# A gated feed-forward kernel: its first loads change queues, and its warm-up is shortened

## The edit

Cond's first load moves from the head of SyncE's queue to the head of ScalarE's, and the first x columns move the other way. The k = 1 weights of block 0, so far the last of three weight pieces on ScalarE's queue, are issued from SyncE's queue, between the second x columns and the k = 1 x columns. The warm-up before cond has four matmuls of 512 columns instead of five, and the one after the scale product ends with one matmul of 128 columns instead of two.

```diff
-WARM_LONG, WARM_SHORT, WARM_LAST = 5, 1, 2
+WARM_LONG, WARM_SHORT, WARM_LAST = 4, 1, 1
...
-            sp.dma_start(cond_norm_sb[:, COND_FIRST[0]], cond_norm_t[:, COND_FIRST[0]]).then_inc(cond_loaded[0], 16)
+            sp.dma_start(xt_sb[:, 0, 0, 0:TOK], x_cols[0, :, 0, 0:TOK]).then_inc(xt_first_loaded[0], 16)
             sp.dma_start(cond_norm_sb[:, COND_FIRST[1]], cond_norm_t[:, COND_FIRST[1]]).then_inc(cond_loaded[1], 16)
             sp.dma_start(xt_sb[:, 0, 0, TOK:body_tokens], x_cols[0, :, 0, TOK:body_tokens]).then_inc(xt_first_loaded[1], 16)
+            sp.dma_start(up_sb[:, 0, 1, :], up_t[:, 0, 1, :]).then_inc(up_first_loaded[EXTRA + 1], 16)
             sp.dma_start(xt_sb[:, 0, 1, :], x_cols[0, :, 1, :]).then_inc(xt_loaded, 16)
...
-            act.dma_start(xt_sb[:, 0, 0, 0:TOK], x_cols[0, :, 0, 0:TOK]).then_inc(xt_first_loaded[0], 16)
-            for n, (k, columns) in enumerate(FIRST_PIECES):
+            act.dma_start(cond_norm_sb[:, COND_FIRST[0]], cond_norm_t[:, COND_FIRST[0]]).then_inc(cond_loaded[0], 16)
+            for n, (k, columns) in enumerate(FIRST_PIECES[:EXTRA + 1]):
                 act.dma_start(up_sb[:, 0, k, columns], up_t[:, 0, k, columns]).then_inc(up_first_loaded[n], 16)
```

## The program it belongs to

```python
# x (16, 256, 256), cond (16, 64), norm_w (256, 64), up_w (2048, 256), down_w (256, 1024), all float32
scale = cond @ norm_w.T + 1.0
ms = jnp.mean(x * x, axis=-1, keepdims=True)
h = x * (scale[:, None, :] * jax.lax.rsqrt(ms + EPS))
u = h @ up_w.T
val, gate = jnp.split(u, 2, axis=-1)
h = val * jax.nn.gelu(gate, approximate=False)
hq = act_quant(h)        # per row, to integers of 8 bits and back
wq = weight_quant(down_w)  # to -1, 0, 1 times one scale
return hq @ wq.T + x
```

## The kernel as it stood

| what | value |
|---|---|
| median of 3 runs | 215.47 us (215.09 to 215.56) |
| the profiled execution's own time | 215.43 us |
| its span | 213.6 us |
| PE busy | 209.8 us (98%) |
| PEld busy | 172.0 us (81%) |
| DVE busy | 178.4 us (83%) |
| ACT busy | 143.4 us (67%) |
| POOL busy | 24.4 us (11%) |
| chain that ended last | PE 98% of the span |
| granted clock of TensorE | 1.00 |
| moved by DMA | 31.69 MB, mean 148 GB/s |

### Its profile

How to read it: one execution, slowest core, us unless ns; L and a number is a source line. 1 busy time by engine, 2 the same in 40 slices (tenths; PEclk the granted TensorE clock), 3 DMA queues, 4 the chain that set the end, 5 groups by cost and what they waited for, 6 DMA issues and landing times.

```text
span 213.6 us, 4160 instructions
## 1 busy us (share of the span) xinstructions
PE 209.8 (98%) x1069; PEld 172.0 (81%) x1069; DVE 178.4 (83%) x392; ACT 143.4 (67%) x204; POOL 24.4 (11%) x122
## 2 busy tenths in 40 slices
PE   8999999999999999999999999999999999999994
PEld 3888888788888888888888788888888888878884
DVE  1699999999898939979598877979689795998884
ACT  4369899998657947369476694567753696745631
POOL 1000331002300140001300032000410004000000
PEclk9999999999999999999999999999999999999999
DMA  5992004965496542963449533785229654254565
GB/s 138 364 412 83 2 0 97 287 150 111 98 289 154 152 98 67 253 156 117 98 153 210 141 122 63 252 190 147 62 60 274 151 139 92 69 85 133 175 109 179
DMA packets 75069, 31.69 MB, mean 148 GB/s; under 512 B 64560, under 2 KB 65712, under 8 KB 74928
## 3 DMA queue, kind: packets, MB, share of 16 engines
q1 hardware_dynamic: 74480, 30.88, 54.0%
q10 hardware_dynamic: 576, 0.66, 1.1%
HBM read 19.47 MB, written 12.06 MB: 148 GB/s over the span
## 4 chain that ended last, share of the span: by engine, by line
PE 98%; DVE 0%; issue 0%; POOL 0%; POOLq 0%
PE gate_ps L486 34%; PE val_ps L486 34%; PE y_ps L513 8%; PE gate_ps L431 3%; PE y_ps L431 3%; PE val_ps L431 3%; PE setup_ps L513 2%; PE spare_ps L513 2%; PE setup_ps L486 2%; PE y_ps L418 1%; PE setup_ps L431 1%; PE spare_ps L486 1%; PE spare_ps L431 1%; PE val_ps L599 0%; PE val_ps L584 0%; PE spare_ps L423 0%
## 5 line engine op out<-in xcount | busy, mean ns | idle before, releaser
L617 ACT ACTIVATE gelu<-gate_ps,rs 128x512 f32<-128x512 f32 x58 | 38.8, 676 | 33.4 <-PE gate_ps L486 29.8
L819 DVE TENSOR_TENSOR h<-val_ps,gelu 128x512 f32<-128x512 f32 x57 | 38.8, 680 | 18.1 <-PE val_ps L486 13.3
L626 ACT ACTIVATE h_round<-h,round_bias,quant 128x1024 f32<-128x1024 f32 x28 | 34.9, 1245 | 20.1 <-DVE quant L872 20.0
L486 PE MATMUL val_ps<-up_hi,xs_hi 128*128 128x512 f32 (+1 forms) x108 | 42.7, 395 | 0.0
L486 PE MATMUL gate_ps<-up_hi,xs_hi 128*128 128x512 f32 x108 | 42.0, 389 | 0.0
L486 PE MATMUL gate_ps<-up_hi,xs_lo 128*128 128x512 f32 x108 | 42.0, 389 | 0.0
L486 PE MATMUL gate_ps<-up_lo,xs_hi 128*128 128x512 f32 x108 | 42.0, 389 | 0.0
L486 PE MATMUL val_ps<-up_hi,xs_lo 128*128 128x512 f32 (+1 forms) x108 | 41.9, 388 | 0.0
L486 PE MATMUL val_ps<-up_lo,xs_hi 128*128 128x512 f32 (+1 forms) x108 | 41.9, 388 | 0.0
L636 ACT ACTIVATE h_int<-h_round 128x1024 bf16<-128x1024 f32 x30 | 41.0, 1366 | 0.9
L886 DVE STREAM_TRANSPOSE h_blocks<-h_int 128x512 int32<-128x512 int32 x30 | 33.4, 1112 | 1.3 <-ACT h_int L636 0.9
(11 more groups left out here) (148 smaller groups left out, 251.5 us busy)
## 6 DMA issues: line engine op xcount, KB each, us to landing
block_rows<-h_blocks SPq DMA_DIRECT2D x30, 256.0 KB, 2.2
h_q<-block_rows SPq DMA_DIRECT2D x120, 64.0 KB, 2.6
x_sb<-x_rows SPq DMA_DIRECT2D x8, 512.0 KB, 3.6
xt_sb<-x_cols SPq DMA_DIRECT2D x7, 512.0 KB, 4.6
y_rows<-x_sb SPq DMA_DIRECT2D x14, 256.0 KB, 2.4
up_sb<-up_t SPq DMA_DIRECT2D x3, 512.0 KB, 8.2
down_sb<-down_t SPq DMA_DIRECT2D x1, 1024.0 KB, 11.1
y_rows<-x_sb SPq DMA_DIRECT2D x4, 128.0 KB, 1.8
```

What stands on the lines that cost most here:

```text
L486: mm = nc.tensor.matmul(out[:, 0:columns.stop - columns.start], x_part, up_part[:, n, k, columns], start=(m == 0), stop=(m == len(every) - 1))
L617: nc.scalar.activation(gelu[:, gelu_slot(i, j, c), :], pair(i, j, c)[0][:, :], ACT.Gelu, scale=rs[:, j:j + 1]).then_inc(gelu_ready, 1)
L626: nc.scalar.activation(h_round[:, slot, :], h_of(i, j)[:, 0:FF], ACT.Identity, scale=quant[:, j:j + 1], bias=bias[:, :])\
L819: nc.vector.tensor_tensor(rows[:, columns], pair(i, j, c)[1][:, :], gelu[:, gelu_slot(i, j, c), :], ALU.mult)\
```

## Expected

TensorE, busy 98% of the span, was taken as the bound; gate products starting 0.3 us earlier, about half kept, gave 215.47 - 0.15, about 215.3 us, range 214.7 to 216.0.

## Timing with the edit

Run time stayed within half a per cent, up by 0.49%.

The changed kernel took 216.26 us at the median of 21 runs (215.15 to 218.18), against 215.47 us (214.76 to 215.72, 21 runs) for the kernel before on the same occasion. The ratio is 1.0049, with a 95% interval of 1.0031 to 1.0067: slower by about 0.8 us at the median. The scatter grew as well, from 0.96 us between the fastest and the slowest run to 3.03 us. The profiled execution of the changed kernel was its slowest, 218.18 us with a span of 216.4 us, so its trace shows the loss at its largest, 2.75 us against the profiled execution of before.

A forecast was written before the change was run, and what follows sets the result against it.

The forecast's parts named there:

- TensorE bounds the kernel and that a shift at the start reaches the end: Whole span: TensorE busy 98%, so an earlier start of the real products should come through to the end almost whole.
- cond lands up to 0.3 us earlier at the head of ScalarE's queue: First loads: cond took 2.7 us on SyncE's queue, x columns 2.4 us on ScalarE's; exchanged, cond gains up to 0.3 us.
- the scale product and the gate products start about 0.3 us earlier: Kernel start: earlier cond, with about 0.4 us of warm-up freed before it, starts the gate products 0.3 us earlier.
- the k = 1 columns going out one load later is covered by slack: Block 0 loads: slack of some 0.8 us before the k = 1 gate products should take a delay up to 0.5 us.
- the moment at which the pace doubles stays where it is: Early gate matmuls: with the pace's doubling unmoved, 0.3 us of slow work is worth 0.15 us of fast work.
- the sum -0.15 us: Whole kernel: about half of the 0.3 us earlier start is kept, 215.47 - 0.15, about 215.3 us.
- strongest counter-case: Warm-up or loads: pace doubles 0.5 us or more later, or k = 1 columns over 0.8 us late; 216.0 us, slower 0.20.

## Looking back

### Why the kernel became slower, and why the prediction was wrong

The main cause is the shorter warm-up: with it, TensorE changes to its upper level later in many executions. In the profiled execution of the changed kernel the level changed 13.3 us after the start, in that of the kernel before 6.9 us after it, and this accounts for the whole 2.8 us by which that execution's span was longer: 6.4 us at (0.43 - 0.23) / 0.43 = 0.47 us lost in each are 3.0 us, and the earlier start of the gate products gives 0.2 us back. Three runs part the warm-up from the loads. The new loads with the old warm-up gave a ratio of 1.0005 to the kernel before (0.9993 to 1.0017), the old loads with the short warm-up 1.0030 (1.0009 to 1.0050), and the old loads with a single matmul of 128 columns left out after the scale product 1.0047 (1.0022 to 1.0073).

The table has the profiled execution of every kernel. The warm-up is given as three numbers: matmuls of 512 columns before the scale product, matmuls of 128 columns before it, and matmuls of 128 columns after it, behind one of 512. The moment is read from the distance of the matmuls' starts (0.43 us for 512 columns at 1.2 GHz, 0.23 us at 2.4 GHz); the granted clock reads 1.00 from start to end in all eight profiles and can't show it.

| kernel | level changes near | its own time |
|---|---|---|
| old loads, warm-up 5, 2, 1 | 4.8 us | 214.94 us |
| new loads, warm-up 5, 1, 1 | 5.4 us | 215.25 us |
| new loads, warm-up 5, 1, 2 | 6.0 us | 215.05 us |
| before (5, 1, 2) | 6.9 us | 215.43 us |
| old loads, warm-up 5, 1, 1 | 10.5 us | 216.75 us |
| new loads, warm-up 4, 1, 2 | 10.5 us | 216.88 us |
| old loads, warm-up 4, 1, 1 | 12.3 us | 217.57 us |
| the change (new loads, 4, 1, 1) | 13.3 us | 218.18 us |

From the first row to the last the time grows with the moment, by about 0.4 us per us. The kernel at 5.4 us took longer than the one at 6.0 us, but TensorE also stood still for 0.30 us in it, for a weight piece that came late.

One and the same kernel seems to meet early and late moments: the kernel with the single matmul left out took 215.2 to 215.5 us in three runs and 216.5 to 216.9 us in five. This is read from times, as only one execution of each kernel was traced. The Trainium skill, page "TensorE: Matmul & The Clock Gate", section "Part 1: The HAM clock gate", says that "the default state is throttled, and activity releases the throttle", and that the watch over activity isn't tied to the start of the kernel, so that the release comes at another place from run to run. The traces agree with the first: all eight start at the lower level, 0.43 us from one matmul of 512 columns to the next. The scatter of the changed kernel, 3.03 us where the kernel before has 0.96 us, fits the second.

Why less warm-up brings the change later is argued, not shown. The likeliest reading is that the missing matmuls leave short holes in TensorE's work ahead of the first gate products. In the changed kernel TensorE stood idle for about 0.1 us before the scale product, and in every kernel with one short matmul after it the first gate weights waited 0.4 us where the kernel before shows no such wait. But with the new loads and all five long matmuls, one short one after the scale product, that same wait was there and the level still changed at 5.4 us. Nor do the moments fall in two clean groups: the eight traces show 4.8 to 6.9 us and 10.5 to 13.3 us, but the changed kernel's 21 runs fill the range from 215.15 to 216.89 us with no step over 0.35 us, and at 0.4 us per us its five runs of 216.1 to 216.3 us would lie in between, at 8 to 9 us (an estimate from the first and last rows of the table).

Point by point:

- That TensorE bounds the kernel and that a shift at the start reaches the end: right. Behind the first gate products 202.7 us remain in both kernels.
- That cond lands up to 0.3 us earlier at the head of ScalarE's queue: too much. It took 2.7 us on either queue in the kernels before and after, and over all eight traces 2.5 to 2.7 us on ScalarE's against 2.7 to 2.8 us on SyncE's.
- That the scale product and the gate products start about 0.3 us earlier: right in size (3.48 instead of 3.73 us, 4.73 instead of 5.04 us), but the whole of it came from the warm-up matmul that had held them. With the new loads and the old warm-up the scale product starts at 3.73 us, as before; with the old loads and the short warm-up at 3.51 us.
- That the k = 1 columns going out one load later is covered by slack: right. VectorE's step on them waited for a product of TensorE, not for the load. The new loads do make the second weight piece late: its rounding starts at 5.68 us instead of 4.98, and with the new loads and the old warm-up at 5.24 us. There the kernel lost nothing (ratio 1.0005).
- That the moment at which the pace doubles stays where it is: wrong, and this is the step that failed. It gave the sum -0.15 us where +0.79 us was measured. The prediction had the later doubling only as its strongest counter-case, with a delay of 0.5 us or more for the 0.5 us of warm-up that is gone, 216.0 us, and a chance of 0.20 for slower. The direction of that case is what happened, but its size was not worked out: at 0.47 us lost per us of delay, 0.5 us would cost 0.2 us, and its 216.0 us needs a delay of well over 1 us. The runs show that the loss isn't the length of what was cut: with 0.1 us of warm-up left out the median rose from 215.06 to 216.47 us, and the profiled execution changed level at 10.5 us, against 6.9 us in that of the kernel before.
- That the scale product's weights wait 0.52 us for cond: right as read, but most of it was no idle time to be won. By the profile's matmul row TensorE worked through it in the kernel before (0.40 of the 0.40 us from 3.40 to 3.80 us, and 0.32 after the change); that work on zeros was what the change took away.

Left open: the long matmul left out alone, with the old loads, was not tried; with the new loads and both short matmuls it gave 1.0044 (1.0016 to 1.0072), but there a late weight piece made a hole of its own in the profiled execution. Whether the new loads add to the loss of the short warm-up is not settled either, since the intervals of the two kernels (1.0009 to 1.0050 and 1.0031 to 1.0067) overlap. Nor is it settled whether the hole counts or the amount of warm-up: moving one short matmul from after the scale product to before it, which keeps the amount, gave 1.0021 (0.9992 to 1.0050).

### What to carry to other kernels

Warm-up matmuls ahead of the first real product are not idle time to be trimmed to the landing of the load. Size them a little too long and spend the 0.1 us: here one short matmul fewer cost 0.5%, and by its length giving it up could win 0.1 us at most. Judge such a change by many runs and by their scatter, and read the level from the distance of equal matmuls, since one profile may show an early or a late change. A wait in the weight-load row isn't by itself idle time of the array, as earlier matmuls may cover it; but a busy matmul row doesn't prove that there is no hole of 0.1 us either, because its ends are modelled.

### What the hardware showed that was not expected

One matmul of 128 columns on zeros, 0.1 us long, made the median 1.4 us faster (216.47 us without it, 215.06 us with it, ratio of the means 1.0047 with interval 1.0022 to 1.0073). The level of TensorE's clock changed between 4.8 and 13.3 us in eight traces of kernels that differ only in a few warm-up matmuls and in the queues and order of the first loads, while the granted clock read 1.00 throughout. A small load of 36 KB took 2.5 to 2.8 us to land, from either queue.
